# A 26-table embedding tower on one core: each transposed unit is copied out of PSUM by two engines, one bank each

## The diff under test

Every transposed unit that is wider than one bank is now read by both engines: ACT copies the first bank (four features), DVE the second. A unit of one bank is read by ACT alone. TensorE now waits for ACT on every ring buffer, and for DVE on each that DVE reads. In DVE's program the read of unit 0 of the next tile comes in gap 1, ahead of the compares of the first lookup of gap 2.

```diff
-def act_copies(t, u):
-    return u % 2 == 0 or 1 <= t <= 3
...
 def dve_reads(n):
     kind, t, u = UNITS[n]
-    return kind == "G" or not act_copies(t, u)
+    return kind == "G" or t_units(t)[u][1] > T_UNIT // 2
 def act_read_count(n):
-    return sum(act_reads(m) for m in range(n + 1))
+    return n + 1
...
-        def transposed_unit(t, u):
+        def transposed_bank(t, u, bank):
             first, n = t_units(t)[u]
-            src = ring[UNIT_NO["T", t, u] % 2][:].rearrange("p b n -> p (b n)")[:, 0:n * P]
+            first, n = first + bank * T_UNIT // 2, min(T_UNIT // 2, n - bank * T_UNIT // 2)
+            src = ring[UNIT_NO["T", t, u] % 2][:, bank, 0:n * P]
             return ct_features(t, first, n), src.rearrange("p (k s g) -> p k s g", k=n, s=SBLK)
...
 # ACT
-                act.copy(*transposed_unit(t, u)).then_inc(ring_read_act, 1)
+                act.copy(*transposed_bank(t, u, 0)).then_inc(ring_read_act, 1)
...
                     read_products(t, g)
-                    if g == 3 and act_copies(nxt, 1) and t < LAST - 1:
+                    if g == 3 and t < LAST - 1:
                         read_transposed(nxt, 1)
-                    if g == 3 and t < LAST - 1:
                         read_transposed(nxt, 2)
...
                     if g == 3 and t == LAST - 1:
+                        read_transposed(nxt, 1)
                         for j in range(N1 - 1):
                             read_piece(PAIRED - 1, j)
                         read_transposed(nxt, 2)
+                        read_transposed(nxt, 3)
...
 # DVE
-                dve.tensor_copy(*transposed_unit(t, u)).then_inc(ring_read_dve, 1)
+                dve.tensor_copy(*transposed_bank(t, u, 1)).then_inc(ring_read_dve, 1)
...
+                if k == 3:
+                    read_transposed(0, 0)
                 if k == 5:
                     read_transposed(0, 1)
+            read_transposed(0, 2)
             dve.wait_ge(lo_made, NO)
-            read_transposed(0, 3)
...
                     if g == GAPS - 1 and t < LAST:
-                        for u in range(1, len(t_units(t + 1)), 2):
-                            if not act_copies(t + 1, u):
+                        for u in range(1, len(t_units(t + 1))):
+                            if dve_reads(UNIT_NO["T", t + 1, u]):
                                 read_transposed(t + 1, u)
-                    for q in [*gap_lookups(t, g)[1:], *gap_lookups(t, g + 1)[:1]]:
+                    for q in gap_lookups(t, g)[1:]:
+                        compare_table(q)
+                    if g == 1 and t < LAST:
+                        read_transposed(t + 1, 0)
+                    for q in gap_lookups(t, g + 1)[:1]:
                         compare_table(q)
```

More of the change, by code:

```diff
@@ L128 @@
 UNIT_NO = {u: n for n, u in enumerate(UNITS)}
-def act_copies(t, u):
-    return u % 2 == 0 or 1 <= t <= 3
-def act_reads(n):
-    kind, t, u = UNITS[n]
-    return kind == "G" or act_copies(t, u)
 def dve_reads(n):
     kind, t, u = UNITS[n]
-    return kind == "G" or not act_copies(t, u)
+    return kind == "G" or t_units(t)[u][1] > T_UNIT // 2
 def act_read_count(n):
-    return sum(act_reads(m) for m in range(n + 1))
+    return n + 1
 def dve_read_count(n):
@@ L475, in ring_free @@
                 if n >= 2:
-                    if act_reads(n - 2):
-                        pe.wait_ge(ring_read_act, act_read_count(n - 2))
+                    pe.wait_ge(ring_read_act, act_read_count(n - 2))
                     if dve_reads(n - 2):
@@ L669, in _ @@
                     read_transposed(0, 0)
+                if k == 5:
+                    read_transposed(0, 1)
                 if k == HEAD_LOOKUPS - 1:
@@ L673, in _ @@
             read_table(HEAD_LOOKUPS - 1)
+            read_transposed(0, 3)
             act.wait_ge(lo_made, NO)
```

## What the kernel has to compute

```python
e = jnp.stack([tbl_0[ids[:, 0]], ..., tbl_25[ids[:, 25]]], axis=1)   # 2048 x 26 x 128
combined = jnp.concatenate([e, r_dense_x[:, None, :]], axis=1)
interact = jnp.einsum('bfd,bgd->bfg', combined, combined)
z = interact[:, _TRIU_I, _TRIU_J]                                    # k=1: 351 pairs
h = jnp.concatenate([z, r_dense_x], axis=1)
h = jnp.maximum(h @ W_top1 + b_top1, 0.0)
h = jnp.maximum(h @ W_top2 + b_top2, 0.0)
y = h @ W_top3
```

## Where the time went without the edit

| what | before |
|---|---|
| median of 3 runs (lowest, highest) | 409.26 us (407.21, 409.82) |
| profiled execution: own time, span of the trace | 408.15 us, 406.3 us |
| PE busy | 377.7 us (93%) |
| DVE busy | 283.0 us (70%) |
| ACT busy | 211.8 us (52%) |
| POOL busy | 283.6 us (70%) |
| ACT copies `ct<-ring` | 35, 48.3 us |
| DVE copies `ct<-ring` | 15, 28.1 us |
| DVE compares into `one_hot` | 476, 190.7 us |
| chain that ended last | PE 68%, POOL 20%, issue 6%, ACT 3%, DVE 2% |

### One profiled run, no edit

One profiled execution on the slowest core, in us unless ns is written; L12 is line 12 of the kernel. 1 busy time (PEld: TensorE's weight loads), 2 busy tenths in 40 slices (PEclk: granted clock), 3 DMA queues, 4 the chain that ended last, 5 costly groups with the idle time before them and its releaser, 6 DMA issues.

```text
span 406.3 us, 7529 instructions
## 1 busy us (share of the span) xinstructions
PE 377.7 (93%) x2861; PEld 340.6 (84%) x2861; DVE 283.0 (70%) x578; ACT 211.8 (52%) x412; POOL 283.6 (70%) x299
## 2 busy tenths in 40 slices
PE   2768879999899999999999999999999999999997
PEld 1656769988889988998899988988889889878886
DVE  2985879888667787778886887777887685244210
ACT  3896618485626354453636446363544637555533
POOL 8877777777777777777777777777777777775000
PEclk9996989999999999999999999999999999999999
DMA  7993122434322434234242332324342251444120
GB/s 201 276 266 88 43 57 53 91 78 100 81 59 65 92 92 87 54 74 116 53 90 69 80 99 66 74 67 89 92 90 55 69 121 52 89 91 98 36 43 12
DMA packets 62729, 35.59 MB, mean 88 GB/s; under 512 B 51616, under 2 KB 56441, under 8 KB 62685
## 3 DMA queue, kind: packets, MB, share of 16 engines
q0 software_dynamic: 9280, 19.02, 18.4%
q1 hardware_dynamic: 52694, 15.44, 17.7%
q10 hardware_dynamic: 720, 0.66, 0.6%
HBM read 29.33 MB, written 5.76 MB: 86 GB/s over the span
## 4 chain that ended last, share of the span: by engine, by line
PE 68%; POOL 20%; issue 6%; ACT 3%; DVE 2%; DMA 1%; POOLq 0%
PE ring L502 20%; POOL rows L420 16%; PE table_out L465 11%; PE table_out L466 10%; PE mlp L518 10%; PE mlp L526 7%; PE ring L487 4%; PE mlp L520 3%; POOL looked_up L420 3%; PE mlp L530 2%; PE spread_ids L431 2%; DVE z L740 2%; ACT z L607 1%; ACT ct L602 1%; DMA rows<-in_tbl,idx 1%
## 5 line engine op out<-in xcount | busy, mean ns | idle before, releaser
L420 POOL DMA_INDIRECT rows<-in_tbl,idx x272 | 259.6, 954 | 82.9 <-issue 82.0
L722 DVE TENSOR_SCALAR one_hot<-spread_ids,row_no 125x256 fp32r<-125x256 f32 x476 | 190.7, 474 | 4.1 <-PE spread_ids L431 1.5
L465 PE MATMUL table_out<-one_hot,tab_hi 125*128 125x256 f32 x472 | 124.5, 299 | 9.6 <-ACT one_hot L597 4.8
L466 PE MATMUL table_out<-one_hot,tab_lo 125*128 125x256 f32 x472 | 118.1, 286 | 0.0
L740 DVE COPY z<-ring 108x416 f32<-108x416 f32 x64 | 57.9, 904 | 83.4 <-PE ring L502 79.7
L502 PEld LDWEIGHTS ring<-ct 128*108 128x108 f32 x1024 | 105.4, 176 | 9.2 <-issue 4.8
L502 PE MATMUL ring<-ct 128*108 128x104 f32 x1024 | 108.4, 259 | 2.1 <-DVE ct L744 1.0
L465 PEld LDWEIGHTS table_out<-one_hot,tab_hi 125*128 125x128 f32 x472 | 90.7, 192 | 18.3 <-issue 6.1
L466 PEld LDWEIGHTS table_out<-one_hot,tab_lo 125*128 125x128 f32 x472 | 90.7, 192 | 0.0
L607 ACT COPY z<-ring 108x416 f32<-108x416 f32 x64 | 58.3, 911 | 52.4 <-PE ring L502 49.5
L584 ACT COPY looked_up<-table_out 128x256 f32<-128x256 f32 x59 | 22.5, 382 | 65.1 <-PE table_out L466 64.8
(11 more groups left out here) (40 smaller groups left out, 173.3 us busy)
## 6 DMA issues: line engine op xcount, KB each, us to landing
z_dram<-z SPq DMA_DIRECT2D x64, 87.8 KB
rows<-in_tbl,idx POOLq DMA_INDIRECT x272, 2.5
z<-in_tbl SPq DMA_DIRECT2D x9, 448.0 KB
pairs<-z_dram SPq DMA_DIRECT2D x14, 117.0 KB
pairs<-z_dram SPq DMA_DIRECT2D x7, 104.0 KB
w_sb<-in_W_top SPq DMA_DIRECT2D x1, 702.0 KB
dense_t<-in_dense_cols ACTq DMA_DIRECT2D x5, 128.0 KB, 2.4
w_sb<-in_W_top SPq DMA_DIRECT2D x1, 512.0 KB
```

The lines of the kernel that those rows point to most:

```text
L420: pool.indirect_dma_start(gathered_rows(t, f), None, tables[table], bass.IndirectOffsetOnAxis(ap=idx[:, t, table:table + 1], axis=0)).then ...
L465: pe.matmul(table_bank(q), tab_hi[0:CROWS, k, c, :], hot, start=(c == 0), stop=False)
L466: pe.matmul(table_bank(q), tab_lo[0:CROWS, k, c, :], hot, start=False, stop=(c == CHUNKS - 1)).then_inc(one_hot_used, 1)
L722: dve.tensor_scalar(one_hot[:, (q * CHUNKS + c) % OH_BUFS, :], ids_bank(q)[0:CROWS, q % 2, :], row_no[0:CROWS, c:c + 1], None, ALU.is_equa ...
```

## Timing with the edit

The kernel now needs 5.3% more time.

| what | before | after |
|---|---|---|
| median of 4 runs (lowest, highest) | 408.7 us (407.21, 409.82) | 431.18 us (426.4, 432.43) |
| ratio, 95% interval | | 1.0531 (1.0442 to 1.0619) |
| profiled execution: own time, span | 408.15, 406.3 us | 430.74, 428.9 us |
| mean granted clock of TensorE in it | 0.987 | 0.968 |

The change costs 22.5 us, more than the 12 us that were forecast and outside the range.

A forecast was written before the change was run, and what follows sets the result against it. From about 105 us TensorE, working without pause, bounds the kernel; before that, POOL's gathers. Stalls of 17 us after hiding, less 2 gained and 3 for other slack, give 12 us lost: 421 us, range 412 to 428.

The forecast's parts named there:

- The waits: Gap 2 lookups, delayed by DVE's copy before its compares: tiles 4 to 12 lose 11.8 us, tiles 0 to 2 lose 8.7.
- 1.2 us for an even lookup: Even lookup in an even tile starts chunk by chunk; stalls about 1.2 us, as TensorE's eight take 2.43 against 3.18 us.
- The sum: Stalls after hiding come to 17 us, less 2 gained and 3 for other slack: 12 us lost, 421 us.
- the forecast's list of waits: TensorE before the change waits 3.3 us for gathered rows, 3.2 for one-hots, 1.4 for DVE's product copies.
- The discounts: Taken off the stalls: up to 3.3 us hidden in TensorE's row waits, 2 us gained, 3 us absorbed by other slack.
- other slack: Slack elsewhere, not located, was said to absorb part of the stalls: 3 us taken off.
- The gain of the shorter copies: A unit's copy falls from 2.08 to some 1.04 us per engine, shortening short waits and two end copies: about 2 us.
- The way to the other side: Delayed compares hide in unseen slack and all TensorE's small waits go: 406 us; chance of faster 0.06.

## Review

### Why the prediction was right in its direction and wrong in its size

**The cause.** The kernel is slower (431.18 us, ratio 1.0531) because DVE, which works in program order, must now wait in gap 1 for TensorE's transposes and copy a bank of them before it may compare the lookup of gap 2; TensorE then waits for the compares. With these two statements swapped and nothing else changed, so that DVE compares first and copies then, the kernel took 407.46 us, ratio 1.0007 (0.9972 to 1.0042) to the kernel before. With only the first unit of each later tile split, read by DVE in the same place, it took 432.99 us. On the queue, the Trainium skill ("TensorE: Matmul & The Clock Gate", the section "Architectural detail: the array is 16× 32×32, not 1× 128×128") says that ScalarE and VectorE take their instructions strictly first in, first out; the trace agrees, as the compares start only 0.94 us after the start of the copy in front of them (208.94 after 208.00 us), though they do not need it.

**The waits: right.** The forecast gave a stall of 2.9 us to each odd lookup in gap 2 of an even tile (6, 8) and of tiles 0 to 2; the trace has five waits of 2.71 us, in just these tiles. It gave 1.2 us to the odd lookups of tiles 7 and 9; the waits are 0.97 and 0.98 us. It gave 1.2 us to the even lookups of tiles 4, 10 and 12, and tile 4 takes 1.27 us longer. The forecast's 1.2 us for an even lookup does not follow from the 2.43 us set beside it as TensorE's time for eight chunks (3.18 - 2.43 = 0.75 us): those belong to an odd lookup with its spread. An even one took about 1.95 us before, from 150.16 to 152.11 us in tile 4, and 3.18 - 1.95 gives the 1.2.

**The clock: the step that failed.** The sum priced each wait by its length alone, with nothing for the work behind it, and ended at 12 us lost, 421 us. But with four of the five long waits TensorE's granted clock fell from 1.00 to 0.50, so that the lookup behind the wait went at half speed too: tile 6 lost 4.3 us (8.21 us from the start of the products to the next layer piece, where it was 3.95), not 2.7. The mean clock fell from 0.987 to 0.968. With six useless matmuls put into each of the five waits the clock was back at 0.988, and the kernel took 422.5 us, 8.7 us less than without them. This one term is most of the 10.2 us between 421 and the measured 431.18. It could have been read from the trace of the kernel before: TensorE's one long wait for the compares ahead of a spread, 3.01 us, which the forecast's list of waits leaves out, was followed there by a clock of 0.50 from 55.7 to 59.1 us, with a lookup matmul every 0.21 us in place of 0.12. On the mechanism, the Trainium skill ("TensorE: Matmul & The Clock Gate", the section "Part 1: The HAM clock gate") says that the low clock is the default and that activity releases it, with the two levels of 1.2 and 2.4 GHz; the trace agrees, with 0.50 from 212.6 us, just after the idle stretch of tile 6, and 1.00 again from 216.0 us, after work without a pause.

**The discounts: about right together.** Of three stalls of 2.9 us in tiles 0 to 2 the forecast let 3.3 us hide in waits that TensorE had anyway, took off 3 us for other slack, and 2 us for shorter copies. Without the clock the loss is 14 us, where it had 12; the runs do not size the three one by one. The gain of the shorter copies is the weakest of these: the tail became 1.0 us shorter, but with the two statements swapped, where every copy wider than a bank is split and none of these waits is left, the ratio of 1.0007 shows no gain.

**The way to the other side: did not come.** The delayed compares found no slack to hide in. DVE had idle time (68% busy), but 37.8 us of it lie just ahead of its copies of transposed banks (9.5 us before), in waits for the transposes, where the new order does not let it compare.

### What to carry to other kernels

When an engine that works in order is given a share of a job, ask first what that share waits for and what stands behind it in the program: here a wait that moves no data cost 10 us of 408, and putting the copy behind the work that others wait for cost nothing that could be measured. Price an idle stretch of a busy TensorE at its length and at what follows it: here 22.5 us, of which some 14 were the waits and the slower even lookups, and some 8.7 the half clock after the waits. Look for a stretch of that kind in the trace before the change: here there was one, with its half clock behind it. Splitting a copy over two engines is worth only the waits that end on that copy; here they were so few (1.5 us in three waits before the products) that halving the copies gave nothing to be measured.

### What the runs showed of the hardware that was not expected

- TensorE's clock fell to half after idle stretches as short as 1.81 us (with one wait and no copy added to the kernel before, after two of five) and 2.71 us (after the change, with four of five), and not after 0.97 us in tiles 7 and 9. The wait of 2.71 us in tile 2 brought no fall after the change, and brought one with only the first unit of each later tile split. So the price of such a wait differs from kernel to kernel at the same length; why was not tried.
- A kernel became faster by work of no use: 30 matmuls more, 8.7 us less.
- A matmul of f32 weights and f32 data with 256 columns stands as two records, 0.217 us apart (22 records for 11 matmuls, 4.77 us); one of the lookups, whose operands are stored as fp32r, stands as one record, and the next begins 0.12 us later.
